# Gates of the first four groups computed by token and transposed on TensorE

**Profile.** One profiled execution on the slowest core, in us unless ns is written; L12 is line 12 of the kernel. 1 busy time (PEld: TensorE's weight loads), 2 busy tenths in 40 slices (PEclk: granted clock), 3 DMA queues, 4 the chain that ended last, 5 costly groups with the idle time before them and its releaser, 6 DMA issues.

```text
span 367.5 us, 5728 instructions
## 1 busy us (share of the span) xinstructions
PE 285.9 (78%) x1506; PEld 215.5 (59%) x1518; DVE 225.3 (61%) x488; ACT 230.8 (63%) x456; POOL 200.5 (55%) x381
## 2 busy tenths in 40 slices
PE   1376467575687997998998895999399999999960
PEld 1254235242575675676876674777288888888640
DVE  4799999999387579839656753452234444444420
ACT  4779877977367696777777666256145555555441
POOL 2455867858546348466565837546044444444542
PEclk9998859695599999999999999899799999999996
DMA  8999968753883530003012101201401111100000
GB/s 261 389 387 374 228 117 160 143 138 89 198 162 62 94 115 2 29 40 105 0 48 75 54 29 77 69 29 42 131 29 57 52 38 59 57 30 24 28 7 0
DMA packets 17406, 37.02 MB, mean 101 GB/s; under 512 B 1503, under 2 KB 1631, under 8 KB 17376
## 3 DMA queue, kind: packets, MB, share of 16 engines
q0 software_dynamic: 6496, 15.74, 18.6%
q1 hardware_dynamic: 10880, 20.92, 17.2%
HBM read 26.68 MB, written 10.76 MB: 102 GB/s over the span
## 4 chain that ended last, share of the span: by engine, by line
PE 36%; POOL 6%; issue 6%; DMA 5%; ACT 4%; DVE 3%; POOLq 0%; ACTq 0%; DVEq 0%; SPq 0%
PE bank_m L1264 4%; PE bank_m L1268 4%; PE bank_m L1265 4%; PE bank_z L1264 3%; PE bank_z L1265 3%; DMA sorted_rows<-r,place 3%; PE bank_z L1268 3%; PE bank_y L1264 3%; PE bank_y L1265 3%; PE bank_y L1268 3%; DMA rows<-sorted_rows 2%; POOL n_d L313 2%; PE bank_tr L1235 2%; PE bank_q L1235 2%; POOL x L353 1%
## 5 line engine op out<-in xcount | busy, mean ns | idle before, releaser
L312 POOL TENSOR_SCALAR n_v<-n_dev 128x1 f32<-128x1 f32 (+1 forms) x46 | 10.1, 220 | 60.9 <-ACT x L626 28.5
L1264 PE MATMUL bank_y<-c_hi,h_hi 128*128 x76 | 32.2, 424 | 3.1 <-ACT h_hi L594 1.5
L1264 PE MATMUL bank_z<-c_hi,a_hi 128*128 x76 | 32.8, 432 | 1.9 <-ACT a_hi L594 1.9
L1264 PE MATMUL bank_m<-f_hi,m_hi 128*128 128x512 f32 x76 | 31.6, 416 | 3.4 <-DVE f_lo L876 2.6
L895 DVE TENSOR_TENSOR act_z<-bank_z,act_z 128x512 f32<-128x512 f32 x19 | 13.1, 691 | 34.3 <-ACT act_z L608 34.3
L358 POOL DMA_INDIRECT out<-r,token_of x19 | 20.6, 1087 | 23.1 <-ACT r L633 19.9
L1265 PE MATMUL bank_z<-c_lo,a_hi 128*128 x76 | 31.7, 417 | 0.0
L1265 PE MATMUL bank_y<-c_lo,h_hi 128*128 x76 | 30.8, 405 | 0.0
L313 POOL TENSOR_TENSOR n_d<-n_v,minus_half 128x1 f32<-128x1 f32 (+1 forms) x46 | 28.3, 615 | 3.8
L1265 PE MATMUL bank_m<-f_lo,m_hi 128*128 128x512 f32 x76 | 30.1, 396 | 0.0
L353 POOL TENSOR_TENSOR x<-x,bias_b 128x512 f32<-128x512 f32 x19 | 25.0, 1315 | 9.0 <-PE bank_q L1235 8.8
(11 more groups left out here) (205 smaller groups left out, 855.6 us busy)
## 6 DMA issues: line engine op xcount, KB each, us to landing
f_sum<-in_factors POOLq DMA_DIRECT2D x7, 1024.0 KB, 10.6
rows<-sorted_rows SPq DMA_DIRECT2D x19, 256.5 KB, 2.9
xs<-in_x SPq DMA_DIRECT2D x8, 512.0 KB, 6.2
c_stage<-in_ctx_t SPq DMA_DIRECT2D x4, 1024.0 KB, 14.3
sorted_rows<-pad_row SPq DMA_DIRECT2D x1, 1539.0 KB, 20.6
w_stage<-in_wf_t SPq DMA_DIRECT2D x1, 1024.0 KB, 8.4
w_stage<-in_wi_t SPq DMA_DIRECT2D x1, 1024.0 KB, 10.6
w_stage<-in_wg_t SPq DMA_DIRECT2D x1, 1024.0 KB, 12.8
```

The lines of the kernel that those rows point to most:

```text
L1264: t.matmul(bank[:], hi[:, c, :], w_hi(c), start=(c == 0), stop=False)
```

**Old kernel.**

- median of 3 runs: 373.16 us (370.56 to 374.07)
- the profiled execution: 369.25 us, span 367.5 us
- TensorE (PE) busy: 285.9 us, 78% of the span
- ScalarE (ACT) busy: 230.8 us, 63%
- VectorE (DVE) busy: 225.3 us, 61%
- GpSimd (POOL) busy: 200.5 us, 55%
- mean granted TensorE clock: 0.92 of full speed

**Task.**

```python
def bitlinear(x, w):                       # rmsnorm, activations to int8 levels, weights to -1, 0, 1
    xn = rmsnorm(x)
    s = 127 / clip(max(abs(xn), axis=-1), 1e-5)          # one factor per token
    ws = 1 / clip(mean(abs(w)), 1e-5)                    # one factor per matrix
    return (round(xn * s) / s) @ (clip(round(w * ws), -1, 1) / ws).T

f = sigmoid(bitlinear(x, Wf)); i = silu(bitlinear(x, Wi)) * (1 - f)
h = scan over tokens: h[t] = f[t] * h[t-1] + i[t]        # one scan per batch row and channel
o = rmsnorm(bitlinear(x, Wg)) * g_norm_weight * silu(h)
x = layernorm(x + bitlinear(o, Wo))
x = layernorm(x + expert(x))       # one of 4 experts per token id: ctx^T of (silu(ctx x) * (ctx x))
x = layernorm(x + x @ sum(factors) / sqrt(8) + bias)
```

**Modification.** For groups 0 to 3 (by_token) the projections of f and i put tokens on the partitions. The token's factor is then one number per partition: GpSimd multiplies it with the weight's factor (gate_scales), and ScalarE applies it as the scale of the tanh and the silu that read PSUM. TensorE transposes the tanh into channel order, from which ScalarE makes the forget gate, and transposes the gated input, which the scans read from PSUM. The rescales, the spread row and its copy are gone for these groups. Some orders move with it: on ScalarE both silus stand ahead of both forget gates, on VectorE the chunks of low_of_ctx are dealt out anew and both gates stand ahead of both scans, and TensorE's project_g stands behind the forget transposes and waits for the forget gates. Groups 4 to 7 are made as before.

```diff
@@ -67,6 +67,16 @@
     return [tile[:, e - w:e].bitcast(d) if d is not I32 else tile[:, e - w:e] for e, w, d in zip(ends, widths, types)]
+def by_token(g):
+
+    return g <= MERGE
+
+
+def rescaled(g):
+
+    return 2 * (g - MERGE - 1)
+
+
 def scattered_group(n):
     return min((n + 3) // 2, N_GROUPS - 1) if n < SURE else N_GROUPS - 1
...
@@ -262,6 +273,17 @@
         link(pool.tensor_scalar(x_ve[:], x_ss[:, i, :], 1.0 / D, EPS, ALU.mult, ALU.add), s.xch)
         link(pool.tensor_tensor(x_r[:, i, :], x_ve[:], minus_half[:], ALU.pow), s.xch)
+    def gate_scales(g):
+        i = g % 2
+        pool.wait_ge(s.x_mc, g + 1)
+        after(pool, s.tanh, 2 * (g - 1))
+        after(pool, s.silu, 2 * (g - 1))
+        for k, m in enumerate((W_F, W_I)):
+            if g == 0:
+                pool.wait_ge(s.wscale, 2 * m + 2)
+            pool.tensor_scalar(x_gate[:, i, k, :], x_mc[:, i, :], w_deq[:, m:m + 1], None, ALU.mult
+                               ).then_inc(s.x_gate, 1)
+
     def scale_g(g):
         i = g % 2
         pool.wait_ge(s.xq_s, g + 1)
...
@@ -517,17 +543,39 @@
                      ).then_inc(s.xqt, 1)
     def max_row(g):
-        act.wait_ge(s.mcb, g + 1)
-        after(act, s.di, 2 * (g - 1))
-        a.activation(mc_row[:, g % 2, :], bank_c[:, 0:GW], ACT.Copy).then_inc(s.mce, 1)
+        act.wait_ge(s.mcb, g - MERGE)
+        after(act, s.di, rescaled(g - 1))
+        a.activation(mc_row[:, g % 2, :], (bank_z if g == MERGE + 1 else bank_c)[:, 0:GW], ACT.Copy
+                     ).then_inc(s.mce, 1)
+
+    def tanh_by_token(g, j):
+        act.wait_ge(s.zf, GT * g + j + 1)
+        act.wait_ge(s.x_gate, 2 * g + 1)
+        after(act, s.tt, 2 * g)
+        after(act, s.ii, GT * (g - 1) + j + 1)
+        a.activation(flat(t_ch[:, j, :, :]), (bank_a, bank_b)[j][:], ACT.Tanh,
+                     scale=x_gate[:, g % 2, 0, j:j + 1]).then_inc(s.tanh, 1)
+
+    def silu_by_token(g, j):
+        act.wait_ge(s.zi, GT * g + j + 1)
+        act.wait_ge(s.x_gate, 2 * g + 2)
+        after(act, s.it, 2 * g)
+        a.activation(flat(i_ch[:, j, :, :]), (bank_c, bank_tr)[j][:], ACT.Silu,
+                     scale=x_gate[:, g % 2, 1, j:j + 1]).then_inc(s.silu, 1)
+
+    def forget_by_token(g, c):
+        act.wait_ge(s.tt, 2 * g + c + 1)
+        after(act, s.scan, 4 * (g - 1) + 2 * c + 2)
+        a.activation(flat(f_ch[:, c, :, :]), (bank_a, bank_b)[c][:], ACT.Copy, bias=0.5, scale=0.5
+                     ).then_inc(s.fe, 1)
...
@@ -640,22 +688,20 @@
         square_x(g, 1)
     weight_sum(W_F)
     x_by_channel(0)
-    max_row(0)
     weight_sum(W_I)
     weight_ready(W_F)
     weight_sum(W_G)
     weight_ready(W_I)
-    tanh_f(0, 0)
-    tanh_f(0, 1)
+    tanh_by_token(0, 0)
+    tanh_by_token(0, 1)
     weight_sum(W_O)
+    silu_by_token(0, 0)
+    silu_by_token(0, 1)
     weight_ready(W_G)
-    forget(0, 0)
-    silu_i(0, 0)
-    silu_i(0, 1)
-    forget(0, 1)
+    forget_by_token(0, 0)
+    forget_by_token(0, 1)
     square_g(0, 0)
     square_g(0, 1)
-    max_row(1)
     x_by_channel(1)
     silu_h(0, 0)
     square_x(2, 0)
@@ -667,19 +713,20 @@
         g, p = turn, turn - 1
         if p >= 1:
             square_1(p - 1)
-        tanh_f(g, 0)
-        tanh_f(g, 1)
+        tanh_by_token(g, 0)
+        tanh_by_token(g, 1)
         square_o(p, 0)
         square_o(p, 1)
         if p >= 1:
             norm_1(p - 1)
-        forget(g, 0)
-        silu_i(g, 0)
-        silu_i(g, 1)
-        forget(g, 1)
+        silu_by_token(g, 0)
+        silu_by_token(g, 1)
+        forget_by_token(g, 0)
+        forget_by_token(g, 1)
         square_g(g, 0)
         square_g(g, 1)
-        max_row(g + 1)
+        if not by_token(g + 1):
+            max_row(g + 1)
         x_by_channel(g + 1)
         if turn == 1:
             weight_ready(W_O)
...
@@ -820,6 +868,12 @@
     def rescale_i(g, c):
         after(dve, s.scan, 4 * (g - 1) + 2 * c + 2)
         rescale(g, c, (bank_b, bank_c)[c], i_ch, s.zi, s.di)
+
+    def gate_by_token(g, j):
+        dve.wait_ge(s.tanh, GT * g + j + 1)
+        dve.wait_ge(s.silu, GT * g + j + 1)
+        i = flat(i_ch[:, j, :, :])
+        v.scalar_tensor_tensor(i, flat(t_ch[:, j, :, :]), 1.0, i, ALU.subtract, ALU.mult).then_inc(s.ii, 1)
     def gate_i(g, c):
         dve.wait_ge(s.tanh, 2 * g + c + 1)
@@ -829,11 +883,16 @@
     def scans(g, c):
         dve.wait_ge(s.fe, 2 * g + c + 1)
-        dve.wait_ge(s.ii, 2 * g + c + 1)
+        if by_token(g):
+            dve.wait_ge(s.it, 2 * g + c + 1)
+            gated = (bank_c, bank_tr)[c][:].rearrange("p (a n) -> p a n", a=PC)
+        else:
+            dve.wait_ge(s.ii, 2 * g + c + 1)
+            gated = i_ch[:, c, :, :]
         after(dve, s.sh, 2 * (g - 1) + c + 1)
         after(dve, s.scan, 4 * (g - 1) + 2 * c + 2)
         for i in range(PC):
-            v.tensor_tensor_scan(h_ch[:, c, i, :], f_ch[:, c, i, :], i_ch[:, c, i, :],
+            v.tensor_tensor_scan(h_ch[:, c, i, :], f_ch[:, c, i, :], gated[:, i, :],
                                  0.0 if g % 2 == 0 else h_ch[:, c, i, GW - 1:GW], ALU.mult, ALU.subtract
                                  ).then_inc(s.scan, 1)
...
@@ -998,19 +1057,16 @@
     order_slots()
     weight_scale(W_I)
     round_weights(W_I)
-    rescale_f(0, 0)
     quantise_x(1)
-    rescale_f(0, 1)
     weight_scale(W_G)
     round_weights(W_G)
-    rescale_i(0, 0)
-    rescale_i(0, 1)
     weigh_eps()
     find_slots()
     next_fills()
-    gate_i(0, 0)
+    gate_by_token(0, 0)
+    gate_by_token(0, 1)
+    weight_scale(W_O)
     scans(0, 0)
-    gate_i(0, 1)
     scans(0, 1)
     dve.wait_ge(s.gw, 16)
     weigh_g(0, 0)
@@ -1020,31 +1076,29 @@
     for turn in range(1, MERGE + 1):
         g, p = turn, turn - 1
-        rescale_f(g, 0)
-        rescale_f(g, 1)
         output(p, 0)
         output(p, 1)
-        if turn == 1:
-            weight_scale(W_O)
-        rescale_i(g, 0)
-        rescale_i(g, 1)
         max_o(p, 0)
         max_o(p, 1)
         scale_x(g + 1)
         quantise_x(g + 1)
         if turn == 1:
+            slot_offsets()
             round_weights(W_O)
-            slot_offsets()
-        gate_i(g, 0)
+        else:
+            low_of_ctx(range(4 * turn - 4, 4 * turn - 1))
+        gate_by_token(g, 0)
+        gate_by_token(g, 1)
+        quantise_o(p)
         scans(g, 0)
-        gate_i(g, 1)
-        quantise_o(p)
         scans(g, 1)
         weigh_g(g, 0)
         weigh_g(g, 1)
         max_x(g + 2, 0)
         max_x(g + 2, 1)
-        low_of_ctx(range(6 * turn - 6, min(6 * turn, N_EXPERTS * KC)))
+        low_of_ctx(range(0, 4) if turn == 1 else range(4 * turn - 1, 4 * turn))
+        if turn == MERGE:
+            low_of_ctx(range(4 * turn, N_EXPERTS * KC))
         residual_1(p)
     low_a(0)
...
@@ -1151,17 +1204,55 @@
     def spread_max(g):
         pe.wait_ge(s.x_mc, g + 1)
-        after(pe, s.di, 2 * g)
+        bank = bank_c
+        if g == MERGE + 1:
+            bank = bank_z
+            pe.wait_ge(s.o, GT * (MERGE - 1) + 1)
+        after(pe, s.di, rescaled(g))
         for j in range(GT):
-            last = t.transpose(bank_c[:, j * P:(j + 1) * P], x_mc[:, g % 2, j:j + 1].to_broadcast([P, P]),
+            last = t.transpose(bank[:, j * P:(j + 1) * P], x_mc[:, g % 2, j:j + 1].to_broadcast([P, P]),
                                ident[:])
         last.then_inc(s.mcb, 1)
-    def by_channel(g, m, c, bank, s_done):
+    def project_by_token(g, m, banks, s_free, s_done):
         pe.wait_ge(s.xqt, g + 1)
         if g == 0:
             pe.wait_ge(s.wready, m + 1)
             pe.wait_ge(s.wready_pool, m + 1)
+        for j in range(GT):
+            for sem_free, count in s_free[j]:
+                after(pe, sem_free, count)
+            for c in range(KC):
+                last = t.matmul(banks[j][:], xq_t[:, j, c, :], w_q[:, m, c, :], start=(c == 0),
+                                stop=(c == KC - 1))
+            last.then_inc(s_done, 1)
+
+    def forget_project(g):
+        project_by_token(g, W_F, (bank_a, bank_b), [[(s.gg, GT * (g - 1) + j + 1)] for j in range(GT)], s.zf)
+
+    def input_project(g):
+        project_by_token(g, W_I, (bank_c, bank_tr),
+                         [[(s.scan, 4 * (g - 1) + 2)], [(s.scan, 4 * g), (s.r, GT * (g - 1))]], s.zi)
+
+    def gates_by_channel(src, banks, s_done):
+        for c in range(2):
+            for i in range(PC):
+                for j in range(GT):
+                    ch = (PC * c + i) * P
+                    last = t.transpose(banks[c][:, i * GW + j * P:i * GW + (j + 1) * P],
+                                       flat(src[:, j, :, :])[:, ch:ch + P], ident[:])
+            last.then_inc(s_done, 1)
+
+    def transpose_forget(g):
+        pe.wait_ge(s.tanh, GT * g + GT)
+        gates_by_channel(t_ch, (bank_a, bank_b), s.tt)
+
+    def transpose_input(g):
+        pe.wait_ge(s.ii, GT * g + GT)
+        gates_by_channel(i_ch, (bank_c, bank_tr), s.it)
+
```

(69 more changed lines are left out.)

**Estimate beforehand.** VectorE was taken to bound the kernel up to about 94 us. Minus 9.6, plus 2.4 for group 0, plus 1.2, plus twice 2.3 is minus 1.4 us: 373.2 becomes 372, range 366 to 378.

**Effect.** The edit cost 1.2% of the run time.

The changed kernel takes 377.75 us (374.47 to 379.68, 4 runs) against 373.56 us before: 1.0123 times as long, with a 95% interval of 1.0074 to 1.0173. The profiled execution took 374.47 us, the fastest of the four, with a span of 372.7 us, 5.2 us more than the 367.5 before. The ratios here compare the undisturbed runs of each kernel alone, so that a ratio can differ from that of the medians.

A forecast was written before the change was run, and what follows sets the result against it.

The forecast's parts named there:

- the other side: Low-clock alternative: project_g and the transposes take twice as long, three turns each wait 2 us more, 378 us; slower side's chance 0.22.
- what is removed: Groups 0 to 3 on VectorE: four rescales fewer each, about 0.6 us apiece, 2.4 us a turn, 9.6 us in all.
- VectorE would stop being the limit: Merged loop: VectorE runs dry at about 8.2 us into the turn, before the scans; in turn 1 rounding of weights fills it.
- the forecast place of the first scan: Behind project_g, the transposes of x and half of the gated input's transposes: first scan near 10.5 us into the turn.
- the shift passes on: After 94 us the order is unchanged, so a shift of the stage's end passes on to the end of the kernel.
- the busier TensorE may keep the clock higher where it counts: Granted clock, 0.81 between 60 and 78 us before the change, may stay higher because TensorE has more work.
- the wait of the scans: VectorE idle 2.3 us before the first scan in each of turns 2 and 3.
- 16 transposes: Gated input back through TensorE before the scans: 16 transposes of 128 columns, 0.11 us each; half of them 0.9 us.
- Its terms (7.5, 1.8, 0.6 and 0.9 us): Time to the first scan: forget gates 7.5 us into the turn, project_g 1.8, transposes of x 0.6, half the sixteen 0.9.
- group 0: Gains nothing, as its gates wait for weight preparation (plus 2.4 us); first output waits about 1.2 us for the projection ahead.

**Why the prediction was wrong.**

**The main cause.** The change takes about 9 us of work off VectorE (225.3 to 216.3 us busy) and puts waits in its place: 17.0 us instead of 3.0 from 12 us to the end of the stage, that is to the last n_mean of the merged loop (93.80 us before, 98.00 after). The new path of the gates goes ScalarE, TensorE, ScalarE, TensorE, and after TensorE has waited for the forget gates (4.83 us in turn 2) it goes on at 1.2 instead of 2.4 GHz; the four plus four matmuls of the G projection, the transposes of x and the first of the gated input, all ahead of the scans, then take nearly twice as long. With TensorE kept busy by unused matmuls in just these waits the kernel took 373.1 us, 1.0018 of the kernel before (0.9981 to 1.0056), instead of 377.75 us and 1.0123 (1.0074 to 1.0173). In its profiled execution turn 2 took 18.84 us instead of 21.33, and the scans there waited 1.59 us instead of 4.10. So the low clock is what makes the change slower, and the other new waits eat the rest of what VectorE saved. The kernel before does not feel the clock in turn 2, since VectorE is busy there for 18.43 of 19 us: with like matmuls the turn took 18.80 us with and without them. Its time with them was 1.0044 of itself (0.9998 to 1.0091), in which their own cost in turn 3 (19.60 us for 17.85) is not told apart.

**Predicted: 372 us, 366 to 378, most likely within 1%.** The 377.75 us measured lie just inside the range, but the forecast was a small gain and the measured sign is a loss. The reason named for the other side, the low clock with 378 us, is the one that held, but that its number fits is in part luck: it had each of three turns wait 2 us more. In the profiled execution the low clock stretched the scans' wait in turn 2 by 2.5 us and in group 0 by about 1.2 us (4.12 us, and 2.95 with TensorE kept busy), the scans of turn 1 did not wait, and those of turn 3 had the full clock; the rest came from waits outside that reason.

**Where the 5.6 us are.** The forecast had the stage end 1.4 us earlier, and it ended 4.2 us later. Up to the end of turn 1 it missed by 2.2 us (with the two chunks of low_of_ctx that leave turn 1, minus 2.4 us forecast, minus 0.17 measured), in turn 2 by 3.8 us (minus 1.3, plus 2.53) and in turn 3 by half a microsecond the other way (plus 2.3, plus 1.84). Of these 5.6 us about 3.7 are the clock, by the two waits above.

**Right: what is removed, and that VectorE would stop being the limit.** The rescales' 0.6 us each did go, 9.0 us of VectorE's busy time in all. VectorE did run dry before the scans in turns 2 and 3 and not in turn 1, for the reason given: the gated input's transposes stand behind the G projection, which waits for the forget gates. At full clock the forecast place of the first scan was near: 10.5 us into the turn, and 10.3 us in turn 3 (78.31 to 88.60 us); in turn 2 it was 14.2 us.

**Right: the shift passes on.** The stage ended 4.2 us later (98.00 for 93.80 us), the span grew by 5.2 us. The part behind the stage took 273.7 to 278.5 us in the eight profiled executions, though none of the runs' edits touches it, so this holds to a few microseconds only.

**Wrong: that the busier TensorE may keep the clock higher where it counts.** This is the step that failed: the sum priced the work ahead of the scans at full clock, 2.3 us of waiting, and kept the low clock as an alternative. As a mean the guess was right: over the stage the granted clock rose from 0.82 to 0.90. But in turn 2 the wait for the forget gates is one long gap. From 60 to 78 us the clock fell from 0.81 to 0.72, TensorE was busy for 10.85 us where it had been for 11.82, and the scans waited 4.10 us. In the kernel before, the low clock stood in places for which VectorE did not wait (the product back in turn 2, four matmuls in 1.89 us); now it stood ahead of the scans. The Trainium skill, page "TensorE: Matmul & The Clock Gate", section "The HAM clock gate", says that the array's clock is set by how busy TensorE has been recently, at 1.2 GHz idle and 2.4 GHz busy. The trace agrees: four matmuls of the G projection took 1.89 us after a gap of 4.83 us, and 1.04 us where the gap was filled.

**Wrong size: the wait of the scans.** It was put at 2.3 us in turns 2 and 3, at full clock. Measured: 4.10 us in turn 2 at the low clock, 0.78 us in turn 3 at the full one, and 1.59 us in turn 2 with the clock kept. The sum had counted 16 transposes, where the rows show 8 of them (four in each of two banks, 0.60 us each four at full clock): one transpose covers 128 tokens by 128 channels, and a group has two by four of these. Its terms (7.5, 1.8, 0.6 and 0.9 us) also add up to 10.8 us into the turn, and not to 10.5. So at full clock the forecast wait of the scans was too long; other waits, below, made up for it, and with TensorE kept busy the kernel was level with before and not 1.4 us faster.

**Wrong size: group 0.** It was to gain nothing and lose 1.2 us at the first output. From the third weight's mean to the first output it took 18.58 us instead of 13.42, 5.2 us more (3.5 us by the clock of the span, 39.31 for 35.80, as that mean came 1.65 us earlier). ScalarE stood idle 3.12 us for the scale factors, two products of 128x2 that took 2.52 us on GpSimd, before the first tanh. The scans waited 4.12 us, since the forget gates stood on ScalarE behind the sum of the fourth weight, both silus and a weight copy, and the G projection behind them; the first output waited 1.85 us, behind a whole projection and transposes, in part at the low clock.

**Left out: two waits of 1.4 to 1.7 us.** In turn 2 the silus came 1.69 us late, because ScalarE's norm stands ahead of them and waited for GpSimd, which had just waited 1.98 us for an accumulating load of the factors. In turn 3 the first output came 1.43 us late, behind the forget projection. With the transposes of silu(h) put ahead of the forget projection the latter was gone, but the time was not better (378.7 us, 1.0176, 1.0118 to 1.0234): in the profiled execution turn 3 then met the low clock, and took 22.43 us instead of 19.69.

**The order is not at fault by itself.** With the gated input's transposes put ahead of the G projection the scans' long waits went, and the kernel took 382.2 us (1.0261): TensorE then idled 4.23, 4.12 and 3.76 us for the gated input in turns 1 to 3 and came back at the low clock, and the G projection ended later. Most of that loss was in turn 1, where ScalarE stood idle 5.55 us for the G projection and the part to its n_mean took 22.59 us instead of 17.67; turn 2 was shorter than the change's, 19.15 for 21.33 us.

**Open.** Whether making group 0's scale factors early saves time was not settled: ten runs spread from 371.1 to 379.2 us, with a median of 377.0. In the profiled execution the first output came 14.82 us after the third weight's mean instead of 18.58, so group 0 was brought back there; turn 3 then met the low clock (22.32 us instead of 19.69), and the part behind the stage took 278.5 us instead of 274.7. With TensorE kept busy and silu(h) first as well the kernel took 375.2 us (1.0052, 1.0003 to 1.0102) and not the 369 to 371 expected: the early factors then delayed GpSimd's half of the second weight, and the first output came after 17.55 us. An order of GpSimd's list that has both early was not measured.

**What to carry to other kernels.**

Taking work off a full engine is worth only what the path that takes its place leaves: write down the new chain per turn, with its handoffs, and see which engine stands idle in it. If that engine is TensorE, cost the work behind the gap at both clock levels, since a detour over TensorE both makes the gap and puts itself behind it; the mean clock of the stage does not tell, as here it rose while the kernel became slower. Where a gap cannot be closed, matmuls into an unused bank are a cheap test of how much the clock is worth, and a kernel that is bound elsewhere is the control.

**What the runs showed of the hardware.**

Unused matmuls made a kernel faster: 44 of them, about 0.22 us each at full clock, took some 4 us off 377.75 us. Whether the clock is low behind a gap does not follow from the gap's length alone: with silu(h) first, one execution had a gap of 3.40 us with full clock behind it (four transposes in 0.66 us) and one of 3.17 us with the low clock behind it (four matmuls in 1.89 us); in the changed kernel a gap of 2.58 us had the full clock behind it (1.04 us for four). The Trainium skill, page "TensorE: Matmul & The Clock Gate", section "The HAM clock gate", says that the hardware watches activity in a window that is free-running and does not reset when the kernel starts. No run here shows that window. Nor does the spread of the times point to it: the changed kernel had 374.47 to 379.68 us, but the kernel before spread as far, 370.60 to 377.82 us in 19 runs.

Small products on GpSimd can take long. The two of group 0's scale factors took 2.52 us, from 21.73 us on, while VectorE went twice over 128x2048 elements (21.18 to 24.09 us); the like pair took 0.56 us at 77.56 us of the same execution. Another of 128x2 took 2.53 us from 53.12 us on, beside 2.49 us of VectorE's low_of_ctx. That VectorE's work held them up is not shown, as no run moved the one without the other.
